# Pairwise field products: x of a tile in one transfer issued when the tile before is done, the ring's wait at TensorE, and the last weights split in 68 and 60 rows

## What was changed

The loads of x for tiles 1 to 7 become one transfer each, with all 16 slabs of a partition in one row of 32 KB (before: two transfers with rows of 16 KB), laid out so in HBM. The transfer is issued when all 64 steps of the tile before are done. Tile 0 keeps two transfers. TensorE and VectorE wait for the one transfer at the first step of each later tile. The wait for a place in the ring moves from VectorE to TensorE, ahead of the matmul into bank 3 of the step that writes the place's first block. The transfer that was split in 68 and 60 rows was one of x in tile 4; now the last transfer of the weights is split so.

```diff
-    load_free = [max(o for o, s in enumerate(STEPS) if any(m // LOAD_SLABS == g for m in slabs_read(s)))
-                 for g in range(LOADS)]
...
+        def w_load_rows(c):
+
+            return [slice(0, 68), slice(68, P)] if c == W_LOADS - 1 else [slice(0, P)]
...
-                sp.dma_start(w_t[:, at], w_dram[c]).then_inc(w_loaded[c], 16)
+                for r in w_load_rows(c):
+                    sp.dma_start(w_t[r, at], w_dram[c, r]).then_inc(w_loaded[c], 16)
...
-            def load_x(t, g):
-                if t:
-                    act.wait_ge(step_done, (t - 1) * N_STEPS + load_free[g] + 1)
-                for r in x_load_rows(t, g):
-                    act.dma_start(x_t[r, g * LOAD_SLABS:(g + 1) * LOAD_SLABS, :].rearrange("p m b -> p (m b)"),
-                                  x_dram[t, g, r]).then_inc(x_loaded[g], 16)
-
-            for t in range(TILES):
-                for g in range(LOADS):
-                    load_x(t, g)
+            def load_x(t, m, end, loaded):
+                act.dma_start(x_t[:, m:end, :].rearrange("p m b -> p (m b)"),
+                              x_dram[t, :, m * COLS:end * COLS]).then_inc(loaded, 16)
+
+            for g in range(LOADS):
+                load_x(0, g * LOAD_SLABS, (g + 1) * LOAD_SLABS, x_loaded[g])
+            for t in range(1, TILES):
+                act.wait_ge(step_done, t * N_STEPS)
+                load_x(t, 0, SLABS, x_loaded[0])
...
-                if q == 0 and s >= STORE_SLOTS:
-                    dve.wait_ge(stored[s % STORE_SLOTS], 16 * (s // STORE_SLOTS))
...
-                    while x_seen <= max(slabs_read(step)) // LOAD_SLABS:
-                        dve.wait_ge(x_loaded[x_seen], x_count(t, x_seen))
+                    while x_seen <= (max(slabs_read(step)) // LOAD_SLABS if t == 0 else 0):
+                        dve.wait_ge(x_loaded[x_seen], 16 * (t + 1))
...
-                        pe.wait_ge(x_loaded[x_seen], x_count(t, x_seen))
+                        pe.wait_ge(x_loaded[x_seen], 16 * (t + 1))
...
+                        if bank == 3:
+                            s, q = divmod(t * BLOCKS + first_block[o], STORE_BLOCKS)
+                            if q == 0 and s >= STORE_SLOTS:
+
+                                pe.wait_ge(stored[s % STORE_SLOTS], 16 * (s // STORE_SLOTS))
```

More of the change, by code:

```diff
@@ L174, in _ @@
         def _(act):
-            def load_x(t, g):
-                if t:
-                    act.wait_ge(step_done, (t - 1) * N_STEPS + load_free[g] + 1)
-                for r in x_load_rows(t, g):
-                    act.dma_start(x_t[r, g * LOAD_SLABS:(g + 1) * LOAD_SLABS, :].rearrange("p m b -> p (m b)"),
-                                  x_dram[t, g, r]).then_inc(x_loaded[g], 16)
-            for t in range(TILES):
-                for g in range(LOADS):
-                    load_x(t, g)
+            def load_x(t, m, end, loaded):
[6 more added lines that the diff above has]
+                load_x(t, 0, SLABS, x_loaded[0])
         @block.vector
         def _(dve):
-            def ring(block):
-                s, q = divmod(block, STORE_BLOCKS)
-                if q == 0 and s >= STORE_SLOTS:
-                    dve.wait_ge(stored[s % STORE_SLOTS], 16 * (s // STORE_SLOTS))
-                return (s % STORE_SLOTS * STORE_BLOCKS + q) * COLS
             for t in range(TILES):
@@ L199, in _ @@
                     block = t * BLOCKS + first_block[o]
-                    while x_seen <= max(slabs_read(step)) // LOAD_SLABS:
-                        dve.wait_ge(x_loaded[x_seen], x_count(t, x_seen))
+                    while x_seen <= (max(slabs_read(step)) // LOAD_SLABS if t == 0 else 0):
+                        dve.wait_ge(x_loaded[x_seen], 16 * (t + 1))
                         x_seen += 1
                     dve.wait_ge(step_ready, t * N_STEPS + o + 1)
-                    at = ring(block)
+                    at = block % (STORE_SLOTS * STORE_BLOCKS) * COLS
                     if step[0] == "four":
@@ L234, in _ @@
                         pe.wait_ge(step_done, so_far - PSUM_SLOTS + 1)
-                    while x_seen <= max(sender for _, _, sender, _ in matmuls(step)) // 2 // LOAD_SLABS:
-                        pe.wait_ge(x_loaded[x_seen], x_count(t, x_seen))
+                    while x_seen <= (max(sender for _, _, sender, _ in matmuls(step)) // 2 // LOAD_SLABS if t == 0 else 0):
+                        pe.wait_ge(x_loaded[x_seen], 16 * (t + 1))
                         x_seen += 1
                     while t == 0 and w_seen <= w_load_end[o]:
-                        pe.wait_ge(w_loaded[w_seen], 16)
+                        pe.wait_ge(w_loaded[w_seen], 16 * len(w_load_rows(w_seen)))
                         w_seen += 1
@@ L258 @@
     fields = [f for m in range(SLABS) for f in fields_of_slab(m)]
-    x_laid = x[:, fields, :].reshape(tiles, COLS, LOADS, LOAD_SLABS, P).transpose(0, 2, 4, 3, 1)
+    x_laid = x[:, fields, :].reshape(tiles, COLS, SLABS, P).transpose(0, 3, 2, 1)
     w_laid = _np.stack([w[side] for side in W_SIDES]).reshape(2, W_LOADS, W_LOAD_PAIRS, DIM, DIM) \
@@ L262 @@
     arrays = {
-        "in_x": _np.ascontiguousarray(x_laid).reshape(tiles, LOADS, P, LOAD_SLABS * COLS),
+        "in_x": _np.ascontiguousarray(x_laid).reshape(tiles, P, SLABS * COLS),
         "in_w": _np.ascontiguousarray(w_laid).reshape(W_LOADS, P, W_LOAD_PAIRS * DIM),
```

## The computation

```python
xi = x[:, IDX_I, :]
xj = x[:, IDX_J, :]
out = jnp.einsum('bpd,ped->bpe', xi, W) * xj
```

## Baseline

| what | value |
| --- | --- |
| time, median of 3 runs | 1321.04 us (1320.99 to 1321.98) |
| profiled execution, its own time | 1321.59 us |
| span of the profiled execution | 1319.8 us |
| TensorE matmul busy | 1038.5 us (79%) |
| VectorE busy | 1143.8 us (87%) |
| DMA, mean over the span | 426 GB/s |
| DMA, written to HBM | 520.09 MB |
| chain that ended last | DMA 65%, VectorE 30%, TensorE 3% |

### One profiled run, no edit

How to read it: one execution, slowest core, us unless ns; L and a number is a source line. 1 busy time by engine, 2 the same in 40 slices (tenths; PEclk the granted TensorE clock), 3 DMA queues, 4 the chain that set the end, 5 groups by cost and what they waited for, 6 DMA issues and landing times.

```text
span 1319.8 us, 9063 instructions
## 1 busy us (share of the span) xinstructions
PE 1038.5 (79%) x4096; PEld 363.1 (28%) x4096; DVE 1143.8 (87%) x544; POOL 0.2 (0%) x4
## 2 busy tenths in 40 slices
PE   5998878887787787887688878788787887888880
PEld 1333322222222232222222223222232222222230
DVE  4999989998898898989789989889898998899990
POOL 0000000000000000000000000000000000000000
PEclk9999999999999999999899999999999998999995
DMA  9999999999999999999999999999999999999997
GB/s 404 429 428 423 433 427 432 436 426 427 432 431 433 422 432 429 435 433 421 427 433 432 430 427 428 429 433 433 428 423 435 430 435 421 432 433 431 433 433 314
DMA packets 20777, 562.36 MB, mean 426 GB/s; under 512 B 2307, under 2 KB 2307, under 8 KB 2307
## 3 DMA queue, kind: packets, MB, share of 16 engines
q1 hardware_dynamic: 18432, 528.23, 93.4%
q10 hardware_dynamic: 2307, 33.56, 6.0%
HBM read 41.68 MB, written 520.09 MB: 426 GB/s over the span
## 4 chain that ended last, share of the span: by engine, by line
DMA 65%; DVE 30%; PE 3%; issue 0%; DVEq 0%
DMA out_laid<-store_ring 64%; DVE store_ring L207 26%; PE products L243 3%; DVE store_ring L219 2%; DVE store_ring L213 2%; DMA x_t<-in_x 1%; DVEq L130 0%; DVEq L192 0%
## 5 line engine op out<-in xcount | busy, mean ns | idle before, releaser
L243 PE MATMUL products<-x_t,w_t 64*128 64x512 f32 x4096 | 1038.5, 628 | 248.6 <-DVE store_ring L207 205.2
L207 DVE TENSOR_TENSOR store_ring<-products,x_t 128x2048 f32<-128x2048 f32 x448 | 995.5, 2282 | 121.1 <-DMA out_laid<-store_ring 104.3
L243 PEld LDWEIGHTS products<-x_t,w_t 64*128 64x128 f32 x4096 | 363.1, 190 | 923.2 <-DVE store_ring L207 569.8
L213 DVE TENSOR_TENSOR store_ring<-products,x_t 128x2048 f32<-128x2048 f32 x32 | 73.2, 2289 | 21.0 <-PE products L243 19.7
L219 DVE TENSOR_TENSOR store_ring<-products,x_t 64x1024 f32<-64x1024 f32 x64 | 78.1, 1220 | 3.5 <-DMA out_laid<-store_ring 2.6
L267 POOL MEMSET const-uint8-127<- 128x1 uint8 x1 | 0.1, 103 | 0.0
L267 POOL MEMSET const-bfloat16-1.0<- 128x1 bf16 x1 | 0.1, 102 | 0.0
L267 POOL MEMSET const-float32-0.0<- 128x1 f32 x1 | 0.1, 99 | 0.2 <-issue 0.2
L267 POOL MEMSET const-float32-1.0<- 128x1 f32 x1 | 0.1, 99 | 0.0
## 6 DMA issues: line engine op xcount, KB each, us to landing
out_laid<-store_ring SPq DMA_DIRECT2D x124, 4096.0 KB, 30.4
x_t<-in_x ACTq DMA_DIRECT2D x15, 2048.0 KB, 20.0
w_t<-in_w SPq DMA_DIRECT2D x4, 1984.0 KB, 24.9
x_t<-in_x ACTq DMA_DIRECT2D x1, 1088.0 KB
x_t<-in_x ACTq DMA_DIRECT2D x1, 960.0 KB
```

The costliest lines, as they stand in the source:

```text
L207: last = nc.vector.tensor_tensor(store_ring[:, at:at + 4 * COLS].rearrange("p (q b) -> p q b", q=4), products[:, slot, :].rearrange("p (q ...
L213: last = nc.vector.tensor_tensor(store_ring[:, at:at + 4 * COLS].rearrange("p (n q b) -> p n q b", n=2, q=2), products[:, slot, :].rearran ...
L243: last = nc.tensor.matmul(products[:, slot, bank * COLS:(bank + 1) * COLS], w_t[half(h), at:at + P], x_t[half(h), sender // 2, :], start=T ...
```

## Measured

New time over old: 1.0542, so slower.

The changed kernel takes 1392.52 us (median of 4 runs, 1390.04 to 1397.41) against 1321.32 us before: a ratio of 1.0542, 95% interval 1.0529 to 1.0554. It is slower by 71 us, and the profiled execution has a span of 1388.3 us where it was 1319.8.

A forecast was written before the change was run, and what follows sets the result against it. DMA engines bound the kernel before; after it, VectorE's end without store waits, 1181.7 us, plus 189 us for seven boundaries gives 1371, plus 20 us of stores 1391 us. Predicted 1389 us, 8 times in 10 between 1362 and 1410.

The forecast's parts named there:

- the load would be exposed at seven boundaries: At seven tile boundaries x is fetched only after the tile's last step, and TensorE and VectorE need all of it.
- The length of a stop: At each tile boundary, the exposed load plus TensorE filling a slot before VectorE starts: some 27 us, 189 us in seven.
- turns of one row of x and one row of a store: On each DMA engine during the load, queues alternate row by row; eight turns, with 32 KB rows 2.44 us each.
- TensorE's first step: At a tile's start TensorE must fill a slot before VectorE starts; at the kernel's start from 14.5 to 18.4 us.
- 8 x 2.44 + 5: Load of x at a boundary: eight turns per engine with 32 KB rows plus some 5 us fixed, estimated as 24 us.
- VectorE's reserve: VectorE's waits for a store to free its place in the ring, 107.7 us, its only reserve, to be used up.
- VectorE's end: End of VectorE's work: 1181.7 us without the store waits, plus 189 us of boundary stops, gives 1371 us.
- the stores behind it: At the kernel's end, about two stores drain after VectorE's end: 20 us.
- The sum of 1391 us: Whole kernel: VectorE's end at 1371 us plus about 20 us of stores draining behind it.
- the DMA engines idle some 10 us at each boundary: At each boundary the queued stores run out before VectorE has filled another 16 blocks: some 10 us idle.
- the wait at TensorE and the rows of 68 and 60: TensorE's wait for a ring slot and the 68/60 row split: no cost that could be sized, the ring being seldom full.
- The strongest way to the other side: At boundaries, load ahead of stores in some 16 us, gaps covered by the ring: 1321 us; within 0.2% had 0.04.

## Review

### Why the prediction was right

The main cause of the 71 us is that the load of x is no longer hidden behind the tile before, but issued at the tile's end and waited for in full at the first step of the next. With the loads of x alone put back to two early halves the kernel took 1323.7 us, against 1392.5 us for the changed kernel and 1321.7 us for the kernel before, run beside it.

- That the load would be exposed at seven boundaries, as TensorE and VectorE both need all of x, was right: VectorE stood still for 203.6 us there. (That no wait for x showed before, after the first tile, was not quite so: TensorE waited for it once, 1.6 us, at the start of the fifth tile, as the load that was split in 68 and 60 rows took some 44 us to land instead of 20. It changes nothing in the sum.)
- The length of a stop was forecast as 27 us, from turns of one row of x and one row of a store and from TensorE's first step. It measured 29.1 us: at the second boundary, 25.8 us for the load and 3.9 us for the first slot. The mechanism held: the two queues moved about as many rows each while they shared the engines. Most of the 2 us was lost in rounding: the forecast's own terms, 8 x 2.44 + 5 = 24.5 us and the 3.9 us read at the kernel's start, come to 28.4 us. In seven stops the 27 us were 15 us short.
- That VectorE's reserve is used up was right, and the reserve was undersized. The forecast took only the 107.7 us that VectorE waited for stores. In fact all of VectorE's idle time outside the stops fell from 145.6 us (121.1 + 3.5 + 21.0) to 25.2 us, 120.4 us, and its busy time fell by 9.0 us, from 1143.8 to 1134.8 us. Together that is 129 us, 22 us more than the forecast took. What fell beyond the waits for stores were waits for TensorE, 16.7 us of which stood ahead of the commonest multiply before; that those came from the full ring as well is likely, but not shown. The lines of the kernel before, then of the changed kernel, whose 221.2 us hold the 203.6 us of the stops:

```profile
L207 DVE TENSOR_TENSOR store_ring<-products,x_t 128x2048 f32<-128x2048 f32 x448 | 995.5, 2282 | 121.1 <-DMA out_laid<-store_ring 104.3
L219 DVE TENSOR_TENSOR store_ring<-products,x_t 64x1024 f32<-64x1024 f32 x64 | 78.1, 1220 | 3.5 <-DMA out_laid<-store_ring 2.6
L213 DVE TENSOR_TENSOR store_ring<-products,x_t 128x2048 f32<-128x2048 f32 x32 | 73.2, 2289 | 21.0 <-PE products L243 19.7
...
L192 DVE TENSOR_TENSOR store_ring<-products,x_t 128x2048 f32<-128x2048 f32 x448 | 986.6, 2278 | 5.4 <-PE products L233 5.4
L204 DVE TENSOR_TENSOR store_ring<-products,x_t 64x1024 f32<-64x1024 f32 x64 | 78.1, 1220 | 2.2 <-PE products L233 1.3
L198 DVE TENSOR_TENSOR store_ring<-products,x_t 128x2048 f32<-128x2048 f32 x32 | 73.2, 2288 | 221.2 <-PE products L233 220.7
```

- That these misses nearly cancel is luck. VectorE's end was forecast at 1371 us and lies at about 1363.7 us (15 us too little for the stops, 22 us too little for the reserve); the stores behind it were given 20 us and took 24.6 us. The sum of 1391 us stands against a span of 1388.3 us and a median of 1392.5 us.
- That the DMA engines idle some 10 us at each boundary was about right. Over the whole kernel their idle time grew by some 58 us, a little over 8 us a boundary. After the second boundary they were busy for 28% of 9.5 us and for 98% of the 103.8 us behind it, so that they idled for 6.8 + 2.1 = 8.9 us.
- One thing the sum doesn't say: the reserve is not one purse for the whole kernel. With the late transfer at only two boundaries, 59 us of stops, the kernel took 1339.3 us, 17.5 us more than the kernel before, though VectorE still waited 85.3 us elsewhere. Each stop used up only some 20 us of the waits around it. With seven stops the ring hardly ever fills (TensorE waits 4.8 us for it), nearly all of the reserve is used up, and the sum over the whole kernel and the loss per boundary come out alike.
- That the wait at TensorE and the rows of 68 and 60 cost nothing that could be sized was about right: in the kernel with the early loads they cost 2 us together, the new layout of x included, and in the changed kernel TensorE waits 4.8 us for the ring.
- The strongest way to the other side, a stop of 16 us that the queued stores cover, did not come about, as no late load of 4 MiB got ahead of the stores: they landed in a median of 25.4 us, the shortest in 23.3 us.

### What to carry to other kernels

When a load moves from behind the work to a boundary, price the stop (the landing beside the traffic that is queued, and the first step of each engine after it), and set against it what stands in the output queue at that moment, not the waits summed over the kernel: two stops of 29 us cost 17.5 us although 85 us of waits remained elsewhere. A transfer that is larger than what the first step needs makes that step wait for all of it: with the two halves both issued late, a stop was 23.3 us instead of 29.1, and the kernel took 1350.9 instead of 1392.5 us. The Trainium skill's "DMA: Bandwidth & Descriptors", section "Rules for kernel authors", advises issuing a transfer early and waiting for it late; here the early halves were worth 69 us.

### What the runs showed of the hardware that was not expected

A split of a transfer's 128 rows into 68 and 60 puts the 16 DMA engines out of step. The trace records the landing signals of a store one by one, and the time from the first to the last of the 16 tells how far apart the engines are (worked out from these signals, one figure per store):

```
kernel before, stores 1 to 40       1.5 to 5.7 us
kernel before, stores 60 to 124    12.8 to 19.1 us   (x of tile 4 is split in 68 and 60 rows)
x in early halves, all stores      12.3 to 18.7 us   (the last weights are split so)
changed kernel, stores 1 to 13     13.1 to 13.6 us   (the same split)
changed kernel, stores 16 to 124    0.2 to 4.0 us    (from the first boundary on)
```

In these figures the lag lasts as long as the engines are never idle, and the first stop of the changed kernel wipes it out. The split weights gave 21 landing signals instead of the 32 of two whole transfers. The Trainium skill, in "DMA: Bandwidth & Descriptors", section "Why a DMA increments its semaphore by 16 and not by 1", says that a transfer issued by SyncE or ScalarE runs on the largest number of engines up to 16 that divides its outer dimension, each posting one signal, and that the issuer writes the rest at once. By that rule 68 rows go to 4 engines and 60 rows to 15: 19 signals and one write each for the rest, 21, as counted. Two of the 21 come at 2.7 and 3.1 us, the others from 31.4 to 43.8 us.

A place in the ring is freed when the last of the 16 engines has signalled, so with engines 13 us apart the others may have less than the ring's depth in their queues; that is argued and not shown. It agrees with the kernel that had the late transfer at two boundaries: the DMA engines idled longer at the first of them (12.5 us, the 16 signals of the stores before it some 12 us and more apart) than at the second (8.2 us, most stores before it about 6 us apart). No run tried it by itself.

TensorE stood idle for 28.3 us at the second boundary, from 332.8 to 361.1 us, and its granted clock, 1.00 before, was 0.54 on average from 335.6 to 365.0 us. So it had the lower of its two levels (1.2 instead of 2.4 GHz) for nearly all of that stretch. Its first step then took 3.8 us by the chain, instead of 1.99 us for the eight matmuls of a later step, and from 365.0 to 374.5 us it had the full clock again (1.00).
